# Two transformer layers on eight cores: the first layer's probabilities are normalised on GpSimd, its causal mask is added on VectorE, and its first layer norm runs by tiles

## The chip, the cores and the metric

The kernel runs on one Trainium2 chip, as one program on all 8 cores. Each core works on 2 of the 16 sequences and no data passes between the cores. A core has five engines that run beside each other and meet only at semaphores: TensorE (PE in the rows; its weight loads are PEld), VectorE (DVE), ScalarE (ACT), GpSimd (POOL) and SyncE (SP, which here only issues DMAs). Each engine works through its own instructions in program order. The metric is the time in microseconds (us) of the slowest core; a kernel's time is the median of its runs.

## What is computed

Two layers, each with attention and a gated feed-forward part side by side on the normalised input; inputs and outputs are float32. The change lies in the first layer's norm and attention:

```python
xn = _layernorm(x, axis=-1)                       # x: 16 sequences of 512 tokens, 128 wide
q = jnp.einsum('qdh,bcd->bhcq', Q, x) * sq        # 16 heads of 64; k and v alike
att = jnp.einsum('bhcq,bhCq->bhcC', q, k) / d_query
causal = jnp.arange(T)[:, None] >= jnp.arange(T)[None, :]
att = jnp.where(causal, att, -jnp.inf)
p = jax.nn.softmax(att, axis=-1)
y = jnp.einsum('bhcC,bhCv->bhcv', p, v)
z = jnp.einsum('dvh,bhcv->bcd', W, y) * (math.sqrt(d_embed / d_value) / num_heads)
```

The first feed-forward part adds silu(gate) * up to the sum, with 384 hidden units. The second layer has 16 heads of 8 with rotated queries and no mask, and a mixture of 8 experts. Neither is changed.

## The kernel before

A core holds its two sequences as tiles of 128 tokens, 4 to a sequence. Matmuls that need more than half precision use pairs of float16 halves, a high and a low one, so weights and activations are split: high = rounded value, low = value minus high. GpSimd does the splits of the weights.

**The first layer's attention** (class `Attention0`) goes over 16 units. A unit is one sequence and one pair of heads, and so 32 heads g = 2u + j in all, with u the unit and j the head of the pair. For each head:

1. TensorE multiplies queries and keys into three PSUM banks, by blocks of 128 query rows: block i has (i + 1) x 128 keys, so 512, 384, 256 and 128 columns, 1280 in all (`scores`, L736). A last matmul per block, of a 128x128 mask by an identity, adds the mask to the diagonal (L738).
2. VectorE takes the negated maximum of each row (`maxima`, L923, four instructions).
3. ScalarE takes the exponential with that bias, and the sums of the rows with it (`exponentials`, L842). Each such instruction is followed by one that reads the accumulated sum.
4. VectorE inverts the sums (L929) and scales the four blocks in SBUF by them, with one scalar per partition (`normalise`, L933); that raises `prob_ready`.
5. TensorE transposes the blocks in ten pieces, in three groups with a PSUM bank each (`turn`, L754); ScalarE copies them out (L853); TensorE weighs the values by them for both heads of the unit (`weigh_values`, L766). ScalarE and VectorE split the result (`y_high`, L861; `y_low`, L938), and TensorE projects it (`project_out`, L779).

The order on each engine is written by hand (`tensor_units`, `scalar_units`, `vector_units`) and interleaves neighbouring units. On TensorE a unit u is: scores of its head 0; projection out of unit u-2; transposes of head 1 of unit u-1; queries and keys of unit u+1; scores of its head 1; values weighed of unit u-1; transposes of its head 0; more queries and keys; values (`project_values`, L714). On VectorE it is: maxima of head 0, a low half (L914), the sum into x (L946), reciprocal and scaling of head 0, maxima of head 1, a low half, `y_low` of unit u-1, reciprocal and scaling of head 1.

**Beside it** (class `Beside`) run the first sequence's feed-forward part, norms and queries of layer 1, at fixed units. Of its matmuls the gates stand at the end of units 4 to 6 (ScalarE takes them), the ups (L1189) in units 5 to 7. GpSimd finishes the gate (L1270 adds one, L1272 multiplies), VectorE multiplies it by the up product (L1250), and that frees PSUM bank 7, which the third group of transposes of head 0 in the same unit needs.

**GpSimd** has its own list: splits of weights, the norm of the second sequence (L578, four tiles of 128x128 with two scalars per partition), the gates, the split of the experts' weights in 12 pieces (L391, L393), a norm of layer 1, and the rotation of its queries. Before most of these it waits for a given count of `prob_ready`, the tables `BEFORE_SPLIT` and `BEFORE_PIECE`, so that its work falls in a chosen head.

**The start.** SyncE loads the first sequence in one DMA. TensorE runs 56 matmuls whose result nobody reads (`warm_up`, L168), then transposes the normalised tiles (L585), then runs 24 more. VectorE computes statistics (L528) and the inverse root by bit tricks and three Newton steps (`Norm.step`), scales the tiles (L578), and with ScalarE splits the transposed result (L590, L595). That releases the first projections (L693).

## Time and profile before

| | us |
|---|---|
| median of 3 runs | 394.88 (394.53 to 395.72) |
| the profiled execution, its own time | 394.68 |
| its span, slowest core | 392.5 (cores: 390.7 to 392.5) |
| TensorE busy in the span | 364.9 (93%) |
| VectorE busy | 296.6 (76%) |
| ScalarE busy | 278.7 (71%) |
| GpSimd busy | 144.2 (37%) |

All rows are of the profiled execution. It took 2.2 us more than its span, and its time lies 0.2 us under the median. Busy times are averages over stages, so the shares of a stage are read from stretches of the span. A matmul's record runs from its start to the end of its result; matmuls overlap, so what one costs TensorE is read from the distance between starts. The first layer's attention takes the span from 14.6 us to 191.8 us, the start the time before, and layer 1 the time after.

### The profile page before, as it was taken

The page shows a single profiled execution, that of the slowest core. Times are in us where ns is not written, and L with a number is a line of the kernel's source. Part 1 is how long each engine was busy: PE and PEld are TensorE (multiplying, and loading weights), DVE is VectorE, ACT ScalarE, POOL GpSimd, SP SyncE. Part 2 cuts the span into 40 slices and gives each one's busy share as a digit, 9 for nine tenths or more (in the row PEclk, how much of TensorE's full clock was granted, in tenths as well). Part 3 has the DMA queues.
Part 4 walks back from the last instruction along what each step waited for, and adds up shares of the span by engine and source line. Part 5 has one row for each costly group of instructions (what it writes and reads, how often), then busy time and mean ns, then how long its engine had stood idle before and what let it go on. Part 6 is the DMA issues. An engine that isn't in the chain of part 4 may idle for free.

```text
span 392.5 us, 8456 instructions; the slowest of 8 cores (390.7 to 392.5 us)
## 1 busy us (share of the span) xinstructions
PE 364.9 (93%) x2978; PEld 212.4 (54%) x2978; DVE 296.6 (76%) x735; ACT 278.7 (71%) x637; POOL 144.2 (37%) x185
## 2 busy tenths in 40 slices
PE   5889999999999999999978797999999999999995
PEld 5546666676667667766635242333333326666663
DVE  3488898778887988887599979997677515565656
ACT  1359798999887889888746665767676765656562
POOL 5513443155331373453280656010000004565651
PEclk9699999999999999999999999999999999999999
DMA  5615555645444253331000000000000000001000
GB/s 132 196 43 121 126 135 129 134 114 126 109 106 108 52 117 81 67 82 42 2 0 2 0 2 2 1 0 2 0 3 0 2 0 2 3 0 29 2 2 27
DMA packets 15209, 20.57 MB, mean 52 GB/s; under 512 B 2752, under 2 KB 9152, under 8 KB 15168
## 3 DMA queue, kind: packets, MB, share of 16 engines
q1 hardware_dynamic: 15024, 19.78, 21.2%
q8 instruction: 24, 0.39, 0.5%
q10 hardware_dynamic: 144, 0.26, 0.4%
q14 instruction: 17, 0.14, 0.2%
HBM read 7.71 MB, written 0.52 MB: 21 GB/s over the span
## 4 chain that ended last, share of the span: by engine, by line
PE 69%; DVE 19%; ACT 4%; DMA 3%; issue 2%; SPq 2%; DVEq 0%; ACTq 0%
PE psum L1018 12%; PE psum L754 7%; DVE at_neg_max L1759 7%; PE psum L736 7%; PE psum L766 6%; PE psum L1571 6%; PE psum L1545 6%; PE psum L1029 5%; PE psum L1558 4%; PE psum L700 3%; PE psum L714 2%; PE psum L779 2%; DVE at_neg_max L923 2%; DVE at_prob L933 2%; ACT at_prob L842 2%
## 5 line engine op out<-in xcount | busy, mean ns | idle before, releaser
L1759 DVE TENSOR_REDUCE at_neg_max<-psum 128x1 f32<-128x512 f32 x128 | 83.4, 684 | 15.7 <-PE psum L1545 15.6
L1710 ACT ACTIVATE at_probT<-psum 128x1024 f32<-128x1024 f32 x64 | 62.6, 1022 | 28.4 <-PE psum L1558 28.0
L842 ACT ACTIVATE at_prob<-psum,at_neg_max 128x512 f32<-128x512 f32 (+3 forms) x128 | 65.8, 527 | 18.2 <-DVE at_neg_max L923 18.1
L923 DVE TENSOR_REDUCE at_neg_max<-psum 128x1 f32<-128x512 f32 (+3 forms) x128 | 53.8, 481 | 6.0 <-PE psum L738 5.8
L1545 PE MATMUL psum<-keys,qT 128*128 128x512 f16 x128 | 46.8, 384 | 8.4 <-DVE at_neg_max L1759 7.3
L1085 POOL TENSOR_TENSOR hidden_lo<-product,hidden_hi 128x512 f16<-128x512 f32 x33 | 37.6, 1160 | 39.4 <-ACT hidden_hi L1074 39.2
L736 PE MATMUL psum<-at_key,at_query 128*128 128x128 f16 (+7 forms) x256 | 46.1, 299 | 1.0 <-DMA at_key<-at_halves 0.7
L853 ACT ACTIVATE at_probT<-psum 128x512 f32<-128x512 f32 (+3 forms) x128 | 45.9, 464 | 0.2
L754 PE MATMUL psum<-ident,at_prob 128*128 128x128 f32 x320 | 41.4, 276 | 1.0 <-DVE at_prob L933 0.8
L933 DVE TENSOR_SCALAR at_prob<-at_prob,at_inv_total 128x128 f32<-128x128 f32 (+3 forms) x128 | 41.4, 386 | 1.1
L1558 PE MATMUL psum<-at_qmT,keys 128*128 128x512 f16 x128 | 37.8, 380 | 2.1 <-ACT at_qmT L1677 1.1
L766 PE MATMUL psum<-at_probT,at_val 128*64 128x512 f32 (+3 forms) x256 | 38.0, 439 | 0.5 <-ACT at_probT L853 0.4
L1545 PEld LDWEIGHTS psum<-keys,qT 128*128 128x128 f16 x128 | 11.5, 96 | 48.6 <-DVE at_neg_max L1759 43.9
L754 PEld LDWEIGHTS psum<-ident,at_prob 128*128 128x128 f32 x320 | 34.4, 141 | 4.1 <-issue 2.8
L1092 DVE TENSOR_TENSOR product<-act_gate,psum 128x512 f32<-128x512 f32 x35 | 24.0, 686 | 13.4 <-PE psum L1018 8.5
L1571 PE MATMUL psum<-at_probT,val 128*32 128x512 f32 x256 | 33.5, 603 | 0.0
L1055 ACT ACTIVATE act_gate<-psum 128x512 f32<-128x512 f32 x32 | 19.1, 597 | 18.8 <-PE psum L1018 18.6
L766 PEld LDWEIGHTS psum<-at_probT,at_val 128*64 128x64 f32 x256 | 17.0, 136 | 21.3 <-issue 16.9
L738 PE MATMUL psum<-causal,identb 128*128 128x128 bf16 x128 | 26.6, 220 | 0.0
L736 PEld LDWEIGHTS psum<-at_key,at_query 128*128 128x128 f16 (+1 forms) x256 | 20.1, 98 | 12.0 <-issue 1.1
L842 ACT ACTIVATION_READ_ACCUMULATOR at_prob<-psum,at_neg_max 128x1 f32 x128 | 26.1, 204 | 0.0
L1114 DVE SCALAR_TENSOR_TENSOR x<-psum,dense_w,x 128x128 f32<-128x128 f32 x64 | 18.0, 343 | 8.6 <-PE psum L1029 8.4
(240 smaller groups left out, 791.7 us busy)
## 6 DMA issues: line engine op xcount, KB each, us to landing
at_key<-at_halves SPq DMA_DIRECT2D x60, 128.0 KB, 2.4
at_query<-at_halves SPq DMA_DIRECT2D x60, 64.0 KB, 2.0
loaded_moe<-in_moe SPq DMA_DIRECT2D x4, 512.0 KB, 4.6
loaded_moe_down<-in_moe_down SPq DMA_DIRECT2D x2, 512.0 KB, 4.5
keys<-in_keys SPq DMA_DIRECT2D x4, 256.0 KB, 3.3
loaded_qk<-in_qk SPq DMA_DIRECT2D x3, 256.0 KB, 10.1
x<-in_L_attn_x SPq DMA_DIRECT2D x2, 256.0 KB, 7.1
loaded_v<-in_v SPq DMA_DIRECT2D x1, 512.0 KB, 3.5
```

The costliest lines, as they stand in the source:

```text
L736: pe.matmul(self.place[i], query[:, i * P:(i + 1) * P], key[:, 0:(i + 1) * P], start=n == 0, stop=False)
L754: mm = pe.transpose(bank[:, at + (i - kb) * P:at + (i - kb + 1) * P], self.prob[j][i][:, kb * P:(kb + 1) * P], self.c.ident[:, :])
L766: mm = pe.matmul(self.mix_bank[j * DQ:(j + 1) * DQ, kb * P:SEQ], self.val[:, kb, j * DQ:(j + 1) * DQ], self.probT[j][kb][:, :], start=kb = ...
L842: op = act.activation(self.prob[j][i][:, :], self.place[i], ACT.Exp, bias=self.neg_max[j][:, i:i + 1], accum_out=self.total[j][:, i:i + 1])
L923: op = dve.tensor_reduce(self.neg_max[j][:, i:i + 1], self.place[i], AX_X, ALU.max, negate=True)
L933: op = dve.tensor_scalar(prob, prob, self.inv_total[j][:, i:i + 1], None, ALU.mult)
L1018: mm = pe.matmul(bank, self.weights[w][:, e, m, k * P:(k + 1) * P], x[a], start=n == 0, stop=n == 2)
L1545: pe.matmul(self.max_bank[n % 2], self.qT[:, g, t * P:(t + 1) * P], self.c.keys[:, s, 0, :], start=True, stop=True).then_inc(self.max_scor ...
L1558: mm = pe.matmul(self.s_bank[half][:, n * SEQ:(n + 1) * SEQ], self.c.keys[:, s, 1, key * P:(key + 1) * P], self.qmT[group % 2][:, :], star ...
L1571: mm = pe.matmul(self.y_bank[s * STRIP:(s + 1) * STRIP, :], self.val[:, key, g * GH + s, :], self.probT[group % 2][:, s, key, :], start=ke ...
L1710: act.activation(self.probT[group % 2][:, s, 2 * half:2 * half + 2, :].rearrange("p k t -> p (k t)"), self.s_bank[half], ACT.Exp, scale=RO ...
L1759: dve.tensor_reduce(self.neg_max[group % 2][:, t, s:s + 1], self.max_bank[n % 2], AX_X, ALU.max, negate=True).then_inc(self.max_done, 1)
```

## The change

Three things change, and the order on GpSimd with them.

**The scaling moves.** VectorE keeps the reciprocal (`invert`). GpSimd scales the four blocks (`normalise`, with the inverted sum as the one scalar per partition, and a second factor of 1.0). GpSimd's list becomes a loop over the 32 heads: scale a head, then a fixed piece of other work (`gpsimd_behind`). The tables of counts are gone; a split's high and low half often stand behind different heads. The work behind the heads is the same as before, but all 12 pieces of the experts' weights now stand behind heads 8 to 19.

**The mask moves.** The mask matmuls go. The mask becomes a 128x512 tile, zero but in its last 128 columns, and VectorE adds its last (i + 1) x 128 columns to block i in the instruction that finds the maximum. That instruction writes the negated, masked scores back to PSUM, and the exponentials take them with a scale of -1.

**The first norm goes by tiles.** The first sequence is loaded in four DMAs, the statistics wait tile by tile, the inverse root has one step less, each transpose waits for its own tile, and the split of the result goes in two halves of 256 columns in two PSUM banks. The unused matmuls become 88 ahead and 14 behind.

```diff
-WARM_UP = (56, 24)
+WARM_UP = (88, 14)
...
-        c.causal = sb("causal", [P, P], BF16)
+        c.causal = sb("causal", [P, SEQ], BF16)
...
-            norm0.turn(pe, 0).then_inc(norm0.turned, 1)
+            norm0.first_turn(pe)
...
-            norm0.low_half(dve, 0, norm0.lo_done)
+            norm0.first_low(dve)
...
             pool.wait_ge(norm0.lo_done, 1)
-            w.split(pool, 0, w.FFN)
-            pool.wait_ge(at0.prob_ready, 5)
-            norm0.normalise(pool, 1)
-            w.split(pool, w.FFN, len(w.rest))
-            beside.gpsimd(pool)
-            w.split_pieces(pool, 2, 8)
-            c.norm1.newton(pool, 0)
-            c.norm1.normalise(pool, 0)
-            w.split_pieces(pool, 8, 12)
-            at1.gpsimd_first(pool)
+            w.split(pool, 0, 2)
+            for g in range(2 * UNITS):
+                at0.normalise(pool, g)
+                gpsimd_behind(pool, c, g)
...
+def gpsimd_behind(pool, c, g):
+    if g == 0:
+        w.split(pool, 2, 3)
+        w.high(pool, 3)
...
+    elif g == 9:
+        w.piece_low(pool, 1)
+        w.split_piece(pool, 2)
+    elif g in (10, 12, 14):
+        k = (g - 10) // 2
+        beside.raise_gate(pool, k)
+        w.piece_high(pool, 3 + k)
+    elif g in (11, 13, 15):
+        k = (g - 11) // 2
+        beside.split_hidden(pool, k)
+        w.piece_low(pool, 3 + k)
...
+    elif g == 26:
+        w.wait_constants(pool)
+        pool.wait_ge(at1.cleared, 2)
+        pool.wait_ge(beside.queries_taken, 1)
+        at1.turn_parts(pool, 0, H, at1.rotating, 0)
+    elif g == 27:
+        at1.add_parts(pool, 0, H, at1.rotating, 0)
+    elif g == 28:
+        at1.take_rest(pool, 0, H, at1.rotating, 0, at1.rotated_ready)
+    elif g == 29:
+        at1.copy_strip(pool, 0, 0, NG - 1)
+    elif g == 30:
+        at1.copy_strip(pool, 0, NG - 1, 1)
...
-        sp.dma_start(c.x[:, 0:NB, :], x[:, 0:NB, :]).then_inc(self.x_loaded[0], 16)
-        sp.wait_ge(self.x_loaded[0], 16)
+        for t in range(NB):
+            sp.dma_start(c.x[:, t, :], x[:, t, :]).then_inc(self.x_landed[t], 16)
+        for t in range(NB):
+            sp.wait_ge(self.x_landed[t], 16)
...
-    ROOT = 4 + 2
+    ROOT = 4 + 1
...
+    def first_low(self, dve):
+        (first, first_bank), (second, second_bank) = self.halves()
+        dve.wait_ge(self.first_hi, 1)
+        dve.tensor_tensor(self.c.xT[1][:, first], first_bank, self.c.xT[0][:, first], ALU.subtract)
+        dve.wait_ge(self.hi_done, 1)
+        dve.tensor_tensor(self.c.xT[1][:, second], second_bank, self.c.xT[0][:, second], ALU.subtract
+                          ).then_inc(self.lo_done, 1)
...
-                    pe.matmul(self.place[i], query[:, i * P:(i + 1) * P], key[:, 0:(i + 1) * P],
-                              start=n == 0, stop=False)
-                mm = pe.matmul(self.place[i][:, i * P:(i + 1) * P], c.identb[:, :], c.causal[:, :],
-                               start=False, stop=True)
+                    mm = pe.matmul(self.place[i], query[:, i * P:(i + 1) * P], key[:, 0:(i + 1) * P],
+                                   start=n == 0, stop=n == len(products) - 1)
...
             op = act.activation(self.prob[j][i][:, :], self.place[i], ACT.Exp, bias=self.neg_max[j][:, i:i + 1],
-                                accum_out=self.total[j][:, i:i + 1])
+                                scale=-1.0, accum_out=self.total[j][:, i:i + 1])
...
-                op = dve.tensor_reduce(self.neg_max[j][:, i:i + 1], self.place[i], AX_X, ALU.max, negate=True)
+                mask = self.c.causal[:, SEQ - (i + 1) * P:SEQ]
+                op = dve.tensor_tensor_reduce(out=self.place[i], in0=self.place[i], in1=mask, scale=-1.0, scalar=-MASKED,
+                                              op0=ALU.add, op1=ALU.min, accum_out=self.neg_max[j][:, i:i + 1])
...
-    def normalise(self, dve, unit, j):
+    def invert(self, dve, unit, j):
         g = 2 * unit.number + j
         dve.wait_ge(self.exp_done, 3 * (g + 1))
         dve.reciprocal(self.inv_total[j][:, :], self.total[j][:, :]).then_inc(self.sums_inverted, 1)
-        dve.wait_ge(self.sums_inverted, g + 1)
+
+    def normalise(self, pool, g):
+        j = g % 2
+        pool.wait_ge(self.sums_inverted, g + 1)
         for i in range(NB):
             prob = self.prob[j][i][:, :]
-            op = dve.tensor_scalar(prob, prob, self.inv_total[j][:, i:i + 1], None, ALU.mult)
+            op = pool.tensor_scalar(prob, prob, self.inv_total[j][:, i:i + 1], 1.0, ALU.mult, ALU.mult)
         op.then_inc(self.prob_ready, 1)
```

On GpSimd, the first gate of `Beside` and its neighbours, in the order before (act_gate is the gate, hidden the split product, moe the experts' weights; the wait is for a semaphore):

```order
L1270 TENSOR_SCALAR act_gate<-act_gate 128x512 [waits beside_gate_taken]
L1272 TENSOR_TENSOR act_gate<-act_gate 128x512 [waits beside_curve_raised]
L1274 TENSOR_SCALAR hidden_0_hi<-product 128x512 [waits beside_product_ready]
L1276 TENSOR_TENSOR hidden_0_lo<-product,hidden_0_hi 128x512 [waits beside_hi_done]
L391 TENSOR_SCALAR moe_hi<-loaded_moe 128x512 [waits at0_prob_ready,w_moe0_loaded]
L393 TENSOR_TENSOR moe_lo<-loaded_moe,moe_hi 128x512 [waits w_piece_hi]
```

and now, with the scaling of head 10 (unit 5, head 0) ahead of the gate and that of head 11 behind it:

```order
L1038 TENSOR_SCALAR at_prob_0<-at_prob_0,at_inv_total 128x128 [waits at0_sums_inverted]
L1038 TENSOR_SCALAR at_prob_1<-at_prob_1,at_inv_total 128x256
L1038 TENSOR_SCALAR at_prob_2<-at_prob_2,at_inv_total 128x384
L1038 TENSOR_SCALAR at_prob_3<-at_prob_3,at_inv_total 128x512
L1372 TENSOR_SCALAR act_gate<-act_gate 128x512 [waits beside_gate_taken]
L1374 TENSOR_TENSOR act_gate<-act_gate 128x512 [waits beside_curve_raised]
L454 TENSOR_SCALAR moe_hi<-loaded_moe 128x512 [waits w_moe1_loaded]
```

The gate, which waited for ScalarE alone, now also stands behind VectorE's reciprocal of head 10 and four scalings.

On VectorE, the middle of a unit before: reciprocal and scaling of head 0, then the maxima of head 1 and a low half:

```order
L929 RECIPROCAL at_inv_total<-at_total 128x4 [waits at0_exp_done]
L933 TENSOR_SCALAR at_prob_0<-at_prob_0,at_inv_total 128x128 [waits at0_sums_inverted]
L933 TENSOR_SCALAR at_prob_1<-at_prob_1,at_inv_total 128x256
L933 TENSOR_SCALAR at_prob_2<-at_prob_2,at_inv_total 128x384
L933 TENSOR_SCALAR at_prob_3<-at_prob_3,at_inv_total 128x512
L923 TENSOR_REDUCE at_neg_max<-psum 128x1 [waits at0_s_ready] x2
L923 TENSOR_REDUCE at_neg_max<-psum 128x1
L923 TENSOR_REDUCE at_neg_max<-psum 128x1 [waits at0_s_ready]
L914 SCALAR_TENSOR_TENSOR at_halves<-psum,at_halves 128x512 [waits at0_hi_done]
```

and now (each mask-and-maximum is an instruction over the block and one that reads the accumulated minimum):

```order
L1031 RECIPROCAL at_inv_total<-at_total 128x4 [waits at0_exp_done]
L1024 ISA psum,at_neg_max<-psum,causal 128x512 [waits at0_s_ready]
L1024 ISA at_neg_max 128x1
L1024 ISA psum,at_neg_max<-psum,causal 128x384 [waits at0_s_ready]
L1024 ISA at_neg_max 128x1
L1024 ISA psum,at_neg_max<-psum,causal 128x128
L1024 ISA at_neg_max 128x1
L1024 ISA psum,at_neg_max<-psum,causal 128x256 [waits at0_s_ready]
```

The four scalings are gone from between the reciprocal and the next head's maxima, and four accumulator reads stand between the maxima.

## Rows read from the trace of the kernel before

**Rows 1.** The page's first part: busy us, share of span, instructions per engine.

```profile
PE 364.9 (93%) x2978; PEld 212.4 (54%) x2978; DVE 296.6 (76%) x735; ACT 278.7 (71%) x637; POOL 144.2 (37%) x185
```

**Rows 2.** Stretches: length, then PE, PEld, DVE, ACT, POOL busy (instructions), granted clock, DMA.

```profile
24.90:131.30 106.40, 103.28 (x927) 71.63 (x927) 90.13 (x242) 92.31 (x283) 40.34 (x48) 1.00 0.50 116
131.30:191.80 60.50, 58.41 (x547) 41.15 (x545) 49.07 (x135) 53.09 (x163) 25.87 (x35) 1.00 0.32 71
```

**Rows 3.** Timeline of TensorE in unit 7: start, length, engine, line, instruction, count.

```profile
95.86 0.22 PE L738 MATMUL psum<-causal,identb 128*128 128x128 bf16 x1
95.92 0.22 PE L779 MATMUL psum<-W_hi,at_yT_hi 128*128 128x128 f16 x1
...
96.59 0.61 PE L754 MATMUL psum<-ident,at_prob 128*128 128x128 f32 x4
```

**Rows 4.** Timeline of VectorE about the same place.

```profile
92.85 0.17 DVE L929 RECIPROCAL at_inv_total<-at_total 128x4 f32<-128x4 f32 x1
...
95.30 1.69 DVE L923 TENSOR_REDUCE at_neg_max<-psum 128x1 f32<-128x512 f32 x4 [0.94 <-PE psum L738]
```

**Rows 5.** Groups by line and form: busy us, mean ns; idle before them.

```profile
L1092 DVE TENSOR_TENSOR product<-act_gate,psum 128x512 f32<-128x512 f32 x35 | 24.0, 686 | 13.4 <-PE psum L1018 8.5 <-ACT act_gate L1055 4.9
...
L842 ACT ACTIVATION_READ_ACCUMULATOR at_prob<-psum,at_neg_max 128x1 f32 x128 | 26.1, 204 | 0.0
```

**Rows 6.** Timeline of GpSimd: the second sequence's norm, two scalars per partition.

```profile
46.40 3.14 POOL L578 TENSOR_SCALAR norm_normed<-x,norm_means,norm_rstd 128x128 f32<-128x128 f32 x4 [3.75 <-DVE at_prob L933]
```

**Rows 7.** Groups of GpSimd by line and form: splits, with constants as scalars.

```profile
L393 POOL TENSOR_TENSOR moe_lo<-loaded_moe,moe_hi 128x512 f16<-128x512 f32 x8 | 9.3, 1159 | 0.7
...
L391 POOL TENSOR_SCALAR moe_hi<-loaded_moe 128x512 f16<-128x512 f32 x8 | 5.0, 619 | 21.6 <-DVE at_prob L933 21.6
...
L480 POOL TENSOR_SCALAR VT_hi<-loaded_v 128x1024 f16<-128x1024 f32 x1 | 1.0, 1049 | 7.3 <-DVE xT_lo L595 7.3
```

**Rows 8.** Timeline: the first reciprocal, the last scaling, the first matmul behind it.

```profile
24.91 0.17 DVE L929 RECIPROCAL at_inv_total<-at_total 128x4 f32<-128x4 f32 x1
...
188.44 1.27 DVE L933 TENSOR_SCALAR at_prob<-at_prob,at_inv_total 128x128 f32<-128x128 f32 x4
...
191.82 0.38 PE L1018 MATMUL psum<-xT_hi,ffn_hi 128*128 128x512 f16 x1
```

**Rows 9.** Timeline of unit 5: GpSimd's gate, VectorE's reciprocal and product.

```profile
74.30 1.27 POOL L1272 TENSOR_TENSOR act_gate<-act_gate 128x512 f32<-128x512 f32 x1
...
75.88 0.18 DVE L929 RECIPROCAL at_inv_total<-at_total 128x4 f32<-128x4 f32 x1
...
79.47 0.67 DVE L1250 TENSOR_TENSOR product<-act_gate,psum 128x512 f32<-128x512 f32 x1
...
81.05 0.69 DVE L938 TENSOR_TENSOR at_yT_lo<-psum,at_yT_hi 128x512 f16<-128x512 f32 x1 [0.90 <-ACT at_yT_hi L861]
```

**Rows 10.** Timeline of the start, VectorE and TensorE.

```profile
2.27 5.46 PE L168 MATMUL psum<-identb 128*128 128x128 bf16 x56 [2.27 <-POOL identb L464]
5.84 0.87 DVE L528 BATCH_NORM_STATS2 norm_stats<-x 128x6 f32<-128x128 f32 x4 [5.84 <-DMA x<-in_L_attn_x]
...
9.81 1.11 DVE L578 TENSOR_SCALAR norm_normed<-x,norm_means,norm_rstd 128x128 f32<-128x128 f32 x4
10.84 0.68 DVE L451 TENSOR_TENSOR QK_lo<-loaded_qk,QK_hi 128x512 f16<-128x512 f32 x1
...
12.76 0.69 DVE L595 TENSOR_TENSOR xT_lo<-psum,xT_hi 128x512 f16<-128x512 f32 x1 [1.24 <-ACT xT_hi L590]
14.58 0.64 PE L693 MATMUL psum<-xT_hi,QK_hi 128*64 128x512 f16 x1
...
17.12 0.38 PE L693 MATMUL psum<-xT_hi,QK_hi 128*64 128x512 f16 x1
...
18.20 0.38 PE L693 MATMUL psum<-xT_hi,QK_lo 128*64 128x512 f16 x1
```

**Rows 11.** One stretch of the start, columns as in rows 2: TensorE's granted clock.

```profile
13.00:14.00 1.00, 1.00 (x12) 1.00 (x10) 0.45 (x1) 0.00 (x0) 0.46 (x1) 0.50 1.07 316
```

More of the change, by code:

```diff
@@ L237, in _ @@
             w.high_half(act)
[L238 removed]
+            norm0.first_high(act)
             at0.scalar_first(act)
@@ L323, in _ @@
                     experts.low(pool, u, k)
+def gpsimd_behind(pool, c, g):
+    w, norm0, norm1, beside, at1 = c.weights, c.norm0, c.norm1, c.beside, c.attention1
+    if g == 0:
+        w.split(pool, 2, 3)
+        w.high(pool, 3)
+    elif g == 1:
+        w.low(pool, 3)
+        w.high(pool, 4)
+    elif g == 2:
+        w.low(pool, 4)
+        w.high(pool, 5)
+    elif g == 3:
+        w.low(pool, 5)
+        w.scale_ffn(pool)
+    elif g == 4:
+        norm0.normalise(pool, 1, range(0, 3))
+    elif g == 5:
+        norm0.normalise(pool, 1, range(3, NB))
+        w.high(pool, 6)
+    elif g == 6:
+        w.low(pool, 6)
+        w.high(pool, 7)
+    elif g == 7:
+        w.low(pool, 7)
+        w.split(pool, 8, 10)
+    elif g == 8:
+        w.split_piece(pool, 0)
+        w.piece_high(pool, 1)
+    elif g == 9:
[9 more added lines that the diff above has]
+        w.piece_low(pool, 3 + k)
+    elif g == 16:
+        w.split_piece(pool, 6)
+        w.piece_high(pool, 7)
+    elif g == 17:
+        w.piece_low(pool, 7)
+        w.split_piece(pool, 8)
+    elif g == 18:
+        w.split_piece(pool, 9)
+        w.piece_high(pool, 10)
+    elif g == 19:
+        w.piece_low(pool, 10)
+        w.split_piece(pool, 11)
+    elif g == 21:
+        norm1.newton(pool, 0)
+    elif g == 22:
+        norm1.normalise(pool, 0, range(0, 3))
+    elif g == 23:
+        norm1.normalise(pool, 0, range(3, NB))
+    elif g == 26:
[11 more added lines that the diff above has]
+        at1.copy_strip(pool, 0, NG - 1, 1)
 class Weights:
@@ L571, in newton, with normalise @@
             done += 4
-    def normalise(self, eng, b):
+    def normalise(self, eng, b, tiles=range(NB)):
         c = self.c
```

198 lines of the change are left out of this document (106 added, 92 removed).

## The prediction

> **What bounds the kernel now.** I read the page's busy shares first, then stretches, then one unit's timeline, then the start. TensorE is busy 93% of the span [rows 1]. In the two stretches of the first layer's attention, from the first reciprocal at 24.9 us to 131.3 (20 heads), and from there to the first matmul of the next part at 191.8 (11 heads and the end) [rows 2, 8], TensorE has 103.3 of 106.4 us and 58.4 of 60.5. So a head takes 5.3 us, and TensorE is what bounds it. ScalarE is next, 92.3 of 106.4; VectorE has 90.1, GpSimd 40.3. Work taken from TensorE can shorten this layer; work taken from VectorE alone cannot, unless somebody waits for it; and GpSimd has room, but not without end: 106.4 - 40.3 = 66 us for 20 heads, 3.3 us a head.
>
> **The masks leave TensorE.** A mask matmul starts at 95.86, the next matmul at 95.92; the twelve of the same width behind it take 0.67 to 96.59, 0.056 each [rows 3]. Its record says 0.22, but that is its way through the array; what it costs is 0.056. There are four a head: 80 x 0.056 = 4.5 us in the first stretch, 44 x 0.056 = 2.5 in the second, if TensorE stays the bound.
>
> **The mask on VectorE.** No row shows that instruction. An operation over 128x512 with one input in PSUM and one in SBUF takes 0.686 us [rows 5]; the four maxima of a head take 1.69 in a row [rows 4]. I take the masking at the same 1.69, plus four reads of the accumulator: between nothing (hidden under the next one) and what ScalarE pays, 0.204 each [rows 5], so 0 to 0.8 a head. Against it the four scalings go, 1.27 [rows 8]. So VectorE gets no longer. Its reads delay the exponentials by some 0.1 us; ScalarE has 14 us of air in 106. I count nothing; the Trainium skill (VectorE: DVE Perf Modes, Two Vector instructions with no wait between them) says that an operation that writes its accumulator out is two instructions, and the order of the new kernel shows them, though no run here shows the price.
>
> **The scaling on GpSimd** is the term that decides; call it T, for the 1280 columns of a head. GpSimd's splits with constants give the slope: 512 columns in 0.619, 1024 in 1.049 [rows 7], so 0.84 ns a column and 0.189 us an instruction. At 128 columns that would be 0.297. The one row with scalars per partition takes 3.14 / 4 = 0.785 for 128 columns, with two of them [rows 6]. So two scalars cost 0.49 more. The new instruction has one, and a constant.
> - Below: the scalar costs nothing. T = 4 x 0.189 + 1280 x 0.00084 = 1.83.
> - Above: one costs as much as two. T = 4 x (0.189 + 0.488) + 1.075 = 3.78. Farther up, the extra may grow with the columns; then T is 4.3 (half of it) to 6.7 (all).
> - Taken: half of it, once an instruction, T = 4 x (0.189 + 0.244) + 1.075 = 2.8, as that row is the only one near.
>
> GpSimd in the first stretch then has 20 x 2.8 = 56 us, and what it had, 40.3, and five pieces of experts' weights that came later before, 5 x (0.619 + 1.159) = 8.9 [rows 2, 7]: 105.2 us. That is more than the 101.9 that TensorE would need, so **GpSimd takes over as the bound**, and gives back the mask's gain.
>
> To it comes a wait. In units 5 to 7 the gate of the feed-forward part now stands behind a scaling in GpSimd's queue. Before, the gate was done at 75.57, ahead of the reciprocal at 75.88, and VectorE's product came at 79.47, 3.4 us behind that reciprocal's end [rows 9]. Now it comes 2.8 + 0.62 + 1.27 = 4.7 us behind it. Behind the product VectorE's queue holds `y_low` (0.69) and the next reciprocal, for which GpSimd waits, with one split of 0.62 to do meanwhile; and TensorE's third group of transposes needs PSUM bank 7, which the product frees. I price it at 0.67 + 0.69 + 0.2 + hand-overs - 0.62, about 1.1 us a unit, 3.3 in three.
>
> Against it, slack: a head's transposes started 3.57 us after its reciprocal's end (93.02 to 96.59, [rows 3, 4]), so T = 2.8 leaves about 0.7 before TensorE stands. First stretch: 105.2 + 3.3 - 0.7 = 107.8 against 106.4, **+1.4**.
>
> Second stretch: GpSimd has 11 x 2.8 = 30.8, and 25.9 - 8.9 = 17.0 [rows 2], 47.8 in 60.5, so it does not bound as a whole. TensorE loses 2.5 us. But the slack of 0.7 was read in a unit with an up product, three matmuls of 0.216 each (17.12 to 18.20 are five steps, [rows 10]) that the units here lack; less four masks it is about -0.2, and the rotation of the queries sits close behind heads 26 to 29. I give back 1.5. At the end, head 31's scaling has nothing beside it: 2.8 - 1.27 = 1.5 more. Sum **+0.5**.
>
> **The start.** The statistics took 0.87 for four tiles behind one DMA [rows 10]. By tiles, three are done when the last lands, if it lands at 5.84 as the whole did: -0.6. One step less of the 15 between 6.71 and 9.81: -0.2. The scaling then starts at 9.0 and ends at 10.1; the weights' low half (0.68) and the two halves of the low split (about 0.4 each) stand behind it on VectorE, ending at 11.5, where it was 12.76 + 0.69 = 13.45. The projections waited longer still, to 14.58, behind 24 unused matmuls. Now 14 of them end at 11.2, and the projections can start at 11.6: -3.0. TensorE's granted clock stood at 0.50, 1.2 GHz, from 13 to 14 [rows 11], after it had been idle from 7.73 to 10.98. The first six projections took 2.54 us, 0.42 each, the later ones 0.216 [rows 10]. The 32 added matmuls fill the idle time (at the 0.0975 of the first 56 they end at 10.8, at 0.056 at 9.5), so I expect the full clock: -1.2. Together **-4.2**, with ends of -2.5 (the clock falls all the same, the last tile lands half a us later) and -4.5.
>
> Sum: 394.7 - 4.2 + 1.4 + 0.5 = **392.4**, made against the profiled execution's 394.7, 0.2 under the median. What a measurement here can tell from no change is about 0.3%, 1.2 us.
>
> **Rivals.**
> - *The scalar costs little* (T from 1.83 to 2.3). For it: with constants GpSimd's rate is that of its splits, and nothing says that the extra is not mostly the second scalar or the subtraction. Then GpSimd needs at most 46 + 49.2 + 3.3 = 98.5 in the first stretch, TensorE bounds at 101.9, units 5 to 7 keep about 1 us, and the second stretch gains about 1.5: 394.7 - 4.2 - 3.5 - 1.5 = 385.5. The Trainium skill (GPSIMD Engine Reference, Engine selection) holds an elementwise operation with one input to be roughly at line rate on GpSimd, the scaling's case; by that T is near this lower end and the time 385, but rows 6 speak against it, and the page says nothing of scalars per partition.
> - *One scalar costs what two do* (T near 3.8), the other side. For it: whatever is set up for scalars may be set up once. GpSimd then has 75.6 + 49.2 + 3.3 = 128 in the first stretch, +21.7, and in the second all slack is gone, some 0.8 us a head, 8 in all: 394.7 - 4.2 + 21.7 + 8 = 420. Halfway, T = 3.3: +12 and +4, 406.5. The point from which it decides: 0.1 us of T is worth 2 us in the first stretch and 0.8 in the second, so the gain of 2.3 is gone at T = 2.9. Against it: two reads, one for each scalar, are the plainer reason for the 0.49.
> - *VectorE's new instruction runs at half rate.* It would hold the exponentials up by 1.7 us a head, of which ScalarE's and TensorE's air hides 0.7: 32 x 1.0 more, near 420. Rows 5 speak against it.
> - *The change does not do what it says* only for the start: the masks do leave TensorE in the order; the clock may still fall.
>
> **How the numbers follow.** First rival 0.29 (385 to 388), the forecast 0.40 (T from 2.5 to 2.9; 388 to 397), second 0.26 (397 to 425 and up), third 0.05. Under 393.5 lie the first rival and 0.25 of the forecast: faster 0.54. Within 0.3%: 0.10. Slower: 0.05 of the forecast, the other two, 0.36. The range from 384 to 410 takes in the first rival but for 0.02, the forecast, and the second up to T = 3.4, about half of it: 0.8.
>
> **What would show it.** Right: the four scalings of a head take 2.8 us on GpSimd; GpSimd is over 9 tenths busy from 21 to 125 us and TensorE waits for the scaling ahead of transposes; the product in units 5 to 7 comes over 4 us behind the reciprocal; the first projections start near 11.6 at the full clock. Wrong: T under 2.4, and TensorE 10 of 10 in units without such waits; or over 3, with TensorE's waits in every unit. A row of 0.8 us for a 512-column block would mean that the extra does not grow with columns; one over 1.5, that it does.

## The result and the profile after

The changed kernel takes 390.33 us (389.79 to 390.63, 4 runs) against 395.15 (394.53 to 395.72) for the kernel before beside it: a ratio of 0.988, 95% interval 0.986 to 0.990, so 4.8 us less. Here and below, runs in which the cores of one die show a lower granted clock and a longer time than those of the other are left out of the medians. The profiled execution has a span of 388.6 us on its slowest core, core 5; that of the kernel before was core 0.

The page's first part, which answers to [rows 1]:

```profile
PE 360.1 (93%) x2872; PEld 204.4 (53%) x2872; DVE 263.6 (68%) x732; ACT 281.5 (72%) x638; POOL 208.2 (54%) x313
```

TensorE's busy time fell by 4.8 us and VectorE's by 33, and GpSimd's rose by 64. The table has the same two stretches as [rows 2], from the first reciprocal to that of head 20, and from there to the first matmul of the next part (length, then PE, PEld, DVE, ACT, POOL busy, granted clock, DMA):

```profile
22.24:128.77 106.53, 101.87 (x846) 67.39 (x846) 70.31 (x240) 93.77 (x283) 89.05 (x138) 0.98 0.49 115
128.77:188.12 59.35, 56.49 (x504) 38.53 (x502) 35.98 (x130) 54.42 (x164) 41.00 (x73) 1.00 0.33 72
```

The first stretch is as long as before (106.53 and 106.40 us), though 80 mask matmuls have left TensorE; the second, with 44 fewer, is 1.2 us shorter. So on these two cores most of the gain lies ahead of the first reciprocal, at 22.24 where it was at 24.91 [rows 8].

GpSimd by line and form, columns as in rows 7: the scaling with one scalar per partition, and the norm with two:

```profile
L1038 POOL TENSOR_SCALAR at_prob<-at_prob,at_inv_total 128x512 f32<-128x512 f32 x32 | 22.2, 693 | 0.0
L1038 POOL TENSOR_SCALAR at_prob<-at_prob,at_inv_total 128x384 f32<-128x384 f32 x32 | 18.7, 585 | 0.0
L1038 POOL TENSOR_SCALAR at_prob<-at_prob,at_inv_total 128x256 f32<-128x256 f32 x32 | 15.3, 478 | 0.0
L1038 POOL TENSOR_SCALAR at_prob<-at_prob,at_inv_total 128x128 f32<-128x128 f32 x32 | 11.9, 371 | 36.2 <-DVE at_inv_total L1031 36.2
L653 POOL TENSOR_SCALAR norm_normed<-x,norm_means,norm_rstd 128x128 f32<-128x128 f32 x12 | 9.4, 789 | 0.1
```

128 columns more cost 0.107 us, the slope of the splits [rows 7], and the rest of one is 0.264 against their 0.189. So one scalar costs about 0.075 us, where 0.244 was forecast. The timeline of unit 6 on GpSimd shows T, the four together, as 2.05 us, with the gate behind it:

```profile
84.73 2.05 POOL L1038 TENSOR_SCALAR at_prob<-at_prob,at_inv_total 128x128 f32<-128x128 f32 x4 [0.52 <-DVE at_inv_total L1031]
86.75 0.62 POOL L1372 TENSOR_SCALAR act_gate<-act_gate 128x512 f32<-128x512 f32 x1
87.45 1.27 POOL L1374 TENSOR_TENSOR act_gate<-act_gate 128x512 f32<-128x512 f32 x1
```

The mask on VectorE, by line and form: the block of 512 columns takes 697 ns, where the plain maximum took 686, and the accumulator read has a record of its own.

```profile
L1024 DVE CUSTOM_DVE_ANT_0 psum<-psum,causal 128x512 f32<-128x512 f32 x32 | 22.3, 697 | 33.6 <-PE psum L836 33.6
L1024 DVE DVE_READ_ACCUMULATOR2_ANT at_neg_max<- 128x1 f32 x128 | 18.1, 142 | 0.0
```

Half rate is ruled out. The read starts together with the next block (both at 160.28 in one unit), so most of its 142 ns is hidden. Yet the four of a head hold VectorE for 1.77 us to the start of its next instruction (159.66 to 161.43), where four plain maxima take 1.60 (158.28 to 159.88 in the run below with the masks back on TensorE).

### What now sets a unit's time

A unit without work beside it (unit 13 here, from the reciprocal of head 26 to that of head 28) takes 9.86 us, 9.92 in the start-alone kernel below. The timeline shows one such round on ScalarE, TensorE and VectorE; lines in between are left out at the dots:

```profile
158.85 1.42 ACT L951 ACTIVATE at_probT<-psum 128x512 f32<-128x512 f32 x4
...
160.32 2.37 PE L864 MATMUL psum<-at_probT,at_val 128*64 128x512 f32 x16
162.63 1.31 PE L852 MATMUL psum<-ident,at_prob 128*128 128x128 f32 x10
163.78 0.38 PE L802 MATMUL psum<-xT_hi,QK_hi 128*128 128x512 f16 x1
...
164.42 0.22 PE L816 MATMUL psum<-VT_hi,xT_hi 128*128 128x128 f16 x1
...
165.09 1.25 PE L836 MATMUL psum<-at_key,at_query 128*128 128x512 f16 x8
...
165.73 0.70 DVE L1024 CUSTOM_DVE_ANT_0 psum<-psum,causal 128x512 f32<-128x512 f32 x1 [1.58 <-PE psum L836]
...
166.58 0.69 ACT L940 ACTIVATE at_prob<-psum,at_neg_max 128x512 f32<-128x512 f32 x1 [0.69 <-DVE at_neg_max L1024]
...
167.34 0.58 ACT L940 ACTIVATE at_prob<-psum,at_neg_max 128x384 f32<-128x384 f32 x1
...
168.71 0.60 ACT L951 ACTIVATE at_probT<-psum 128x512 f32<-128x512 f32 x1
```

Read it as a ring. ScalarE's copies of the transposes end at 160.27; values are weighed from 160.32; transposes, projections, values and scores follow on TensorE without a gap; VectorE needs the first block of these scores, ScalarE its maximum, and behind the exponentials come the next copies. From start to start: 1.47 + 2.31 + 1.15 + 0.64 + 0.67 + 0.64 + 0.85 + 2.13 = 9.86 us. Each link waits for the one before. TensorE's own work in a unit is shorter: it stands 0.20 us between the scores from 159.03 and the weighing, and 0.23 between the transposes from 166.85 and 168.23, so 9.43. ScalarE waits 0.69. The scaling is no link. In units 5 and 6 two groups of the feed-forward part's matmuls (0.75 and 0.65 us) stand in the same ring, and 9.86 + 1.40 = 11.26 is what these units take.

I call this theory L (the loop). The ring was read only after the first four of the runs below. They were set up with a cruder theory A: the start gives most of the gain, no other engine is in the way, and ScalarE comes up as the bound once the masks are gone. Its rivals are S, that ScalarE's total work bounds (what A became); G, that GpSimd's queue took the gain of the masks; rival T, that TensorE still bounds (not the time T of the scaling); and V, that the masking on VectorE took it.

### The profile page after: what moved, and what is told of

It reads as the page before. It is cut to its first block, busy times and chain, and to the rows that moved or that the text cites. A ratio compares the mean times of both kernels' runs of the same rounds, so it can differ in the third digit from the quotient of the medians.

```text
span 388.6 us, 8353 instructions; the slowest of 8 cores (385.6 to 388.6 us)
## 1 busy us (share of the span) xinstructions
PE 360.1 (93%) x2872; PEld 204.4 (53%) x2872; DVE 263.6 (68%) x732; ACT 281.5 (72%) x638; POOL 208.2 (54%) x313
## 4 chain that ended last, share of the span: by engine, by line
PE 69%; DVE 15%; ACT 9%; issue 3%; DMA 1%; POOL 1%; SPq 0%; DVEq 0%; ACTq 0%
PE psum L1123 12%; PE psum L864 9%; PE psum L852 8%; DVE at_neg_max L1862 7%; PE psum L1674 6%; PE psum L1648 6%; PE psum L1134 5%; PE psum L836 5%; PE psum L1661 4%; ACT at_probT L951 4%; PE psum L802 3%; ACT at_prob L940 3%; PE psum L816 3%; PE psum L877 2%; DVE psum L1024 2%
## 5 line engine op out<-in xcount | busy, mean ns | idle before, releaser
L1038 POOL TENSOR_SCALAR at_prob<-at_prob,at_inv_total 128x128 f32<-128x128 f32 (+3 forms) x128 | 65.7, 532 | 36.2 <-DVE at_inv_total L1031 36.2
L1024 DVE CUSTOM_DVE_ANT_0 psum<-psum,causal 128x512 f32<-128x512 f32 (+3 forms) x128 | 59.0, 523 | 33.6 <-PE psum L836 33.6
L940 ACT ACTIVATE at_prob<-psum,at_neg_max 128x512 f32<-128x512 f32 (+3 forms) x128 | 66.8, 545 | 11.4 <-DVE at_neg_max L1024 11.4
L836 PE MATMUL psum<-at_key,at_query 128*128 128x128 f16 (+7 forms) x256 | 41.3, 301 | 0.4 <-ACT at_prob L940 0.4
L1648 PEld LDWEIGHTS psum<-keys,qT 128*128 128x128 f16 x128 | 11.5, 96 | 48.4 <-DVE at_neg_max L1862 43.7
L836 PEld LDWEIGHTS psum<-at_key,at_query 128*128 128x128 f16 (+1 forms) x256 | 21.8, 98 | 17.7 <-ACT at_prob L940 1.2
L940 ACT ACTIVATION_READ_ACCUMULATOR at_prob<-psum,at_neg_max 128x1 f32 x128 | 28.1, 220 | 0.0
L1877 POOL CAST packed_max<-at_neg_max 128x8 f16<-128x8 f32 x8 | 1.8, 220 | 48.1 <-DVE at_neg_max L1862 48.1
L1123 PE MATMUL psum<-xT_hi,moe_hi 128*128 128x512 f16 x64 | 24.3, 379 | 0.0
```

The lines of the kernel that those rows point to most:

```text
L836: mm = pe.matmul(self.place[i], query[:, i * P:(i + 1) * P], key[:, 0:(i + 1) * P], start=n == 0, stop=n == len(products) - 1)
L940: op = act.activation(self.prob[j][i][:, :], self.place[i], ACT.Exp, bias=self.neg_max[j][:, i:i + 1], scale=-1.0, accum_out=self.total[j] ...
L1024: op = dve.tensor_tensor_reduce(out=self.place[i], in0=self.place[i], in1=mask, scale=-1.0, scalar=-MASKED, op0=ALU.add, op1=ALU.min, accu ...
L1038: op = pool.tensor_scalar(prob, prob, self.inv_total[j][:, i:i + 1], 1.0, ALU.mult, ALU.mult)
L1123: mm = pe.matmul(bank, self.weights[w][:, e, m, k * P:(k + 1) * P], x[a], start=n == 0, stop=n == 2)
L1648: pe.matmul(self.max_bank[n % 2], self.qT[:, g, t * P:(t + 1) * P], self.c.keys[:, s, 0, :], start=True, stop=True).then_inc(self.max_scor ...
```

## The experiments

Units are compared by the distance between reciprocals of neighbouring even heads. "Plain" units are those without work beside them, units 8, 11 and 13 in the changed kernel. Dots in the code mark lines left out.

**The start alone** (the kernel before, with only the first norm's change):

```diff
-WARM_UP = (56, 24)
+WARM_UP = (88, 14)
...
-            norm0.turn(pe, 0).then_inc(norm0.turned, 1)
+            norm0.first_turn(pe)
...
-            norm0.low_half(dve, 0, norm0.lo_done)
+            norm0.first_low(dve)
...
```

> The kernel before with only the first norm by tiles (four loads, split in halves, one step less, 88 and 14 unused matmuls); masks stay on TensorE, scaling on VectorE. Theory A (the start gives most of the gain, attention little, since ScalarE comes up as the bound once the masks are gone): 2.5 to 3.0 us under before, about 392.3. Rival (the start gave only the 2.0 us by which the first projections come earlier, the rest is attention): about 393.2. The step of the prediction, 4.2 us: 391.0.

It takes 390.83 us against 395.08, ratio 0.989 (0.987 to 0.991): 4.25 less, the prediction's 4.2 to the tenth, more than I then expected. The whole rest of the change is worth the 0.50 us between 390.83 and 390.33, no more than a measurement tells apart here.

**The masks back on TensorE**, scaling on GpSimd:

```diff
...
-                op = dve.tensor_tensor_reduce(out=self.place[i], in0=self.place[i], in1=mask, scale=-1.0, scalar=-MASKED,
-                                              op0=ALU.add, op1=ALU.min, accum_out=self.neg_max[j][:, i:i + 1])
+                op = dve.tensor_reduce(self.neg_max[j][:, i:i + 1], self.place[i], AX_X, ALU.max, negate=True)
```

> The changed kernel with the four mask matmuls a head back on TensorE, the plain maxima on VectorE and the exponentials without a scale. A: TensorE and ScalarE lie within 0.1 us a unit of each other, so TensorE's 7 us of masks cost only about 2: 392.0 to 393.0. Rival T (TensorE is still what bounds): the whole 7 us come back, 397. Rival V (VectorE's masking holds the exponentials up and took the gain): no slower than the changed kernel, 390 or less.

It takes 390.30 us, ratio 0.989 (0.987 to 0.990): the same as with the masks gone. A plain unit takes 9.90 us, and TensorE is busy in all of it, 9.70 of 9.86 in the changed kernel:

```profile
157.52:167.42 9.90, 9.90 (x92) 7.00 (x90) 6.12 (x14) 9.09 (x29) 8.96 (x13) 1.00 0.38 81
```

With masks TensorE needs 9.43 + 8 x 0.056 = 9.88 us; without them the loop takes 9.86. The 0.45 us taken from TensorE buys 0.04. That is where the masks' 7 us went. Rival T falls, and so does A's 392 to 393. The number is V's too (390 or less), and V is right in part. The 9.90 here is TensorE's total and not the loop. The timelines of VectorE and of ScalarE show the loop's links with plain maxima:

```profile
164.46 1.69 DVE L1025 TENSOR_REDUCE at_neg_max<-psum 128x1 f32<-128x512 f32 x4 [1.63 <-PE psum L838]
165.24 0.69 ACT L942 ACTIVATE at_prob<-psum,at_neg_max 128x512 f32<-128x512 f32 x1 [0.68 <-DVE at_neg_max L1025]
...
165.92 0.57 ACT L942 ACTIVATE at_prob<-psum,at_neg_max 128x384 f32<-128x384 f32 x1
...
167.27 0.99 ACT L953 ACTIVATE at_probT<-psum 128x512 f32<-128x512 f32 x2
```

From the maximum to the first exponential it is 0.78 us, 0.85 in the changed kernel; from there to the copies 2.03, where the changed kernel's 2.13 has the second exponential waiting for the masked maxima of its group (0.76 behind the first, 0.68 here). So masking on VectorE makes the loop about 0.17 us longer in each unit. Without it the loop would take some 9.69, an estimate from these rows, and the masks' going would be worth 0.2 a unit and not 0.04; no run tested that. In units 5 and 6, where TensorE's total with masks is 11.19, the loop's 11.26 is even the longer of the two.

**The scaling back on VectorE**, masks on VectorE:

```diff
-                at0.normalise(pool, g)
+                pool.wait_ge(at0.prob_ready, g + 1)
...
         dve.reciprocal(self.inv_total[j][:, :], self.total[j][:, :]).then_inc(self.sums_inverted, 1)
+        self.normalise(dve, g)
...
```

> The changed kernel with the four scalings of a head back on VectorE behind the reciprocal; GpSimd waits for them at the same places of its list. A (neither VectorE nor GpSimd bounds): within 1.5 us of the changed kernel's 390.3, a little under it, since the first and the last head are ready 0.8 us earlier each: 389 to 390. Rival G (GpSimd's queue took the gain of the masks): 385 to 387. Rival (VectorE in order: head 1's maxima wait 1.27 us behind head 0's scaling): 394 or more.

It takes 393.42 us, ratio 0.996 (0.995 to 0.998), and 10.2 us a plain unit. A was wrong, G too; the third expectation has the direction and came near. VectorE's timeline has the reason:

```profile
172.18 0.18 DVE L1031 RECIPROCAL at_inv_total<-at_total 128x4 f32<-128x4 f32 x1
172.39 1.28 DVE L1039 TENSOR_SCALAR at_prob<-at_prob,at_inv_total 128x128 f32<-128x128 f32 x4
173.58 0.69 DVE L1024 CUSTOM_DVE_ANT_0 psum<-psum,causal 128x512 f32<-128x512 f32 x1
```

Head 1's scores start at 172.21 (and the changed kernel's maximum follows them by 0.64); here the maximum stands behind the scaling and starts at 173.58, and ScalarE waits 0.48 us for it. So the four versions read, in us:

| | scaling on VectorE | scaling on GpSimd |
|---|---|---|
| masks on TensorE | 390.83 | 390.30 |
| masks on VectorE | 393.42 | 390.33 |

All four have the new start; the first, the start alone, also has the old order on GpSimd. The mask's move gains nothing in either column; beside a scaling on VectorE it costs 2.6.

**A second scalar**, a column of ones, in two and in all four scalings:

```diff
...
-            op = pool.tensor_scalar(prob, prob, self.inv_total[j][:, i:i + 1], 1.0, ALU.mult, ALU.mult)
+            second = self.ones[:, 0:1] if i in (0, 1) else 1.0
+            op = pool.tensor_scalar(prob, prob, self.inv_total[j][:, i:i + 1], second, ALU.mult, ALU.mult)
```

> The changed kernel with a second scalar per partition (a column of ones) in the two smaller of the four scalings: two scalars took 0.789 us at 128 columns where one takes 0.371, so T should go from 2.05 to about 2.9 us, the prediction's value. A: GpSimd gets 17 us more in the first 20 heads, 106 of 106.5, and becomes the bound there: 393 to 395. By the prediction's sum with the measured start: 393.5 to 394. Rival (GpSimd's waits for reciprocals give way first, TensorE never waits): 390 to 391.

> The changed kernel with a second scalar per partition (ones) in all four scalings of a head: T from 2.05 to about 3.7 us, the prediction's rival on the other side. GpSimd then has 20 x 3.7 + 49 = 123 us in the first 20 heads, for which the changed kernel takes 106.5. By the prediction's rate of 2 us for 0.1 of T above the break-even of 2.9: about 410 to 420. Theory L (a loop through ScalarE and TensorE sets a unit's 9.86 us; the scaling lies beside it until GpSimd has no idle time left): nothing in the second stretch, the overflow of the first, 123 - 106 = 17, so about 405 to 407.

They take 390.25 and 390.91 us. The experiment missed its size and so taught something else (all four, by line and form):

```profile
L1042 POOL TENSOR_SCALAR at_prob<-at_prob,at_inv_total,at_ones 128x128 f32<-128x128 f32 x32 | 14.5, 452 | 26.0 <-DVE at_inv_total L1034 25.7
```

A second scalar costs 0.08 us (452 against 371), not 0.42, so T went only to 2.20 and 2.39. The norm's 0.789 for the same 128 columns has other reasons than its scalars; which (the subtraction, or a destination that is not the source), no run tells.

**A longer scaling**: the largest block first, and once more by 1.0 at the end.

```diff
-        for i in range(NB):
+        for i in (3, 0, 1, 2):
...
+        pool.wait_ge(self.largest_scaled, g + 1)
+        pool.tensor_scalar(largest, largest, 1.0, 1.0, ALU.mult, ALU.mult).then_inc(self.prob_ready, 1)
```

> The changed kernel with the largest block scaled first and, behind the other three, once more by 1.0: T from 2.05 to about 2.75 us, near the prediction's 2.8. By the prediction's step (GpSimd then bounds the first 20 heads, and the slack is used up in the second stretch): +1.4 and +0.5 against before where T = 2.05 would give -3.5 and -1.5, so 7 us slower than the changed kernel, 397. Theory L (the scaling stands 1.5 us clear of head 0's transposes and 0.8 of head 1's; GpSimd in the first 20 heads has 89 + 14 = 103 of 106.5): 0.5 in each of three units with a gate and under 1 elsewhere, 391 to 393.

T is 2.64 us (80.83 to 83.47), the time 394.11, ratio 0.9985 (0.997 to 0.9998): 3.8 slower than the changed kernel, between the two forecasts. Units 8 and 13 stay at 9.86. The time is lost where GpSimd's list is full: 12.24 and 11.70 us in units 5 and 6 for 11.26, 10.60 in unit 1 for 9.96, 10.45 in unit 11 for 9.86. TensorE's waits for the scaling, over the whole span (in all, times, longest):

```profile
PE psum L853 <- POOL at_prob L1044: 7.0, 8, 3.0
```

in place of the changed kernel's

```profile
PE psum L852 <- POOL at_prob L1038: 3.2, 2, 2.4
```

They are 3.8 us longer in total, much as the time is. So GpSimd can hold the others up, as the prediction had it, but unit by unit and not by its total (96.7 of 106 us busy from 22 to 128).

**ScalarE's copy of the values on VectorE**, ahead of head 0's maxima:

```diff
-                self.copy_values(act, unit - 1)
                 self.c.beside.scalar(act, u - 1, 1)
...
+            if exists(unit - 1):
+                self.copy_values(dve, unit - 1)
             self.maxima(dve, unit, 0)
```

> The changed kernel with ScalarE's copy of the values (0.60 us a unit) moved to VectorE, ahead of head 0's maxima. Theory L (the loop: first exponential of head 0, exponentials, copies of the other head's transposes, weighing, transposes, projections, values, scores, first maximum, 9.86 us a unit; ScalarE waits 0.69 us in it right behind that copy): the copy lies in ScalarE's wait, so nothing or, as the maximum starts a little later, up to 2 us slower: 390 to 392.5. Theory S (ScalarE's total work bounds): 0.41 to 0.6 us a unit less until TensorE's 9.45 bounds, 384 to 385.

It takes 391.14 us, plain units 10.02. ScalarE lost 9 us of work and nothing became faster, since the copy had lain in its wait; and the maximum, a link, starts 0.81 us behind its scores, where the changed kernel has 0.64. S falls.

**One more ScalarE instruction** behind each head's exponentials:

```diff
...
         op.then_inc(self.exp_done, 1)
+        if k == len(self.SHARE) - 1 and g < 2 * UNITS - 1:
+            act.activation(self.unused[:, 8 * g:8 * g + 8], self.c.ident[:, 0:8], ACT.Copy)
```

> The changed kernel with one unused ScalarE instruction (8 columns, about 0.2 us or less) behind the exponentials of every head. Theory L: the one behind head 0 lies in the loop, the one behind head 1 in ScalarE's wait of 0.69 us: 16 x 0.2 = 3.2 slower, 393.0 to 393.8. Theory S (ScalarE's total): 32 x 0.2 = 6.4, 396.5. If TensorE's total bounds: 390.3 to 391.

It takes 391.76 us, 1.43 more. I had its size wrong:

```profile
169.79 0.21 ACT L942 ACTIVATION_READ_ACCUMULATOR at_prob<-psum,at_neg_max 128x1 f32 x1
169.88 0.21 ACT L946 ACTIVATE at_unused<-ident 128x8 f32<-128x8 f32 x1
169.98 1.42 ACT L955 ACTIVATE at_probT<-psum 128x512 f32<-128x512 f32 x4
```

The new instruction, the second line, has 0.21 us on record, but the next starts 0.10 behind it. Two stand in a unit, and a plain unit grew by 0.09, to 9.95: one of the two counts, and 16 x 0.09 = 1.4. With S it would be 0.2 a unit, with rival T nothing. This is L's number.

**The loop shortened**: scores of the next head 0 ahead of the values, the copy of the values on VectorE.

```diff
             self.scores(pe, unit, 0)
-            if exists(unit - 2):
-                self.project_out(pe, unit - 2)
             if exists(unit - 1):
+                self.project_values(pe, unit - 1)
                 for k in range(len(self.TURNS)):
                     self.turn(pe, unit - 1, 1, k)
+            if exists(unit - 2):
+                self.project_out(pe, unit - 2)
...
```

> The changed kernel with TensorE's scores of the next head 0 ahead of the values (0.67 us), the other head's transposes ahead of the projection out, and the copy of the values on VectorE behind head 0's maxima. Theory L: the loop gets 0.67 us shorter, so TensorE's own 9.45 us become the bound in plain units: 0.3 to 0.4 us in each of some 12 units, 385 to 387. Theory S would give the 0.6 us of ScalarE that moved as well, so about the same; it differs from L in the run that moves the copy alone. If TensorE's total bounds already: 390.

It takes 391.31 us: a miss. Plain units came to 9.82 only, for the scaling had become a link (TensorE's transposes waited 0.20 for it), and units 5 and 6 went to 11.57, where the projection out waited for VectorE's copy (0.2 each time).

**The waits that looked costly**: gates a head earlier on GpSimd, first and last head's scaling on VectorE.

```diff
+        beside.raise_gate(pool, 0)
     elif g in (10, 12, 14):
         k = (g - 10) // 2
-        beside.raise_gate(pool, k)
...
+        if k + 1 < NHID:
+            beside.raise_gate(pool, k + 1)
...
+        if g in self.ON_VECTOR:
+            self.normalise(dve, g)
...
```

> The changed kernel with GpSimd's gates one head earlier (behind the work of heads 9, 11 and 13 in place of 10, 12 and 14), and the scaling of the first and the last head on VectorE. By the waits of the trace: VectorE's product waits 1.2 us for the gate in each of three units, and TensorE 2.4 for the first head's scaling and 0.9 for the last's, of which VectorE's 1.27 us in place of 2.05 give back 0.8 each: 387.0 to 388.5, if those waits are in the loop; 390 if they are hidden.

It takes 389.36 us, ratio 0.986 (0.985 to 0.988). Units 5 and 6 stay at 11.26, so the 1.2 us that VectorE waited there three times lay beside the path. Of the 1.0 us under the changed kernel, none can come from these units; the two ratios' intervals overlap, so that it comes from the first and the last head, which were changed too, is not shown.

**The shorter loop and these moves together**, with the reciprocal of head 1 ahead of its low half and the copy of the values between the maxima:

> As the run before it, and with the loop shortened in the ten units without a gate or queries: scores of the next head 0 ahead of the values, the other head's transposes ahead of the projection out, the copy of the values on VectorE between its maxima, the reciprocal ahead of the low half. Theory L: 9.45 to 9.7 us in place of 9.86 in these units, so 1.5 to 4 us under the run before it: 384 to 387. If TensorE's total already bounds: equal to it.

Its two runs took 388.09 and 388.67 us. Plain units take 9.64, units 5 and 6 11.60. The values stayed where they were in the six units with a gate or queries, but their copy, the transposes and the projection out had moved there too. The last version leaves all of these as they were in those six units:

```diff
+            if exists(unit - 1) and u - 1 not in self.VALUES_FIRST:
+                self.project_values(pe, unit - 1)
+                for k in range(len(self.TURNS)):
+                    self.turn(pe, unit - 1, 1, k)
             if exists(unit - 2):
                 self.project_out(pe, unit - 2)
...
```

> The version before it with the shorter loop only where it paid: in units 4, 5, 6, 12, 14 and 15 the values, their copy on ScalarE and the projection out stand as in the changed kernel; in the other ten the scores of the next head 0 come ahead of the values, and VectorE copies these. In the profile of the version before it plain units took 9.64 us against 9.86, and the units with a gate 11.60 against 11.26, where TensorE stood for VectorE's copy. Theory L: both at the lower of the two, so some 0.34 x 3 + 0.3 x 2 less than its 386.3 us span and 388.1 us single run: 386 to 387 us. If TensorE's total bounds: 389 as without the shorter loop.

It takes 386.78 us, ratio 0.980 (0.978 to 0.981): 3.5 less than the changed kernel, 8.3 less than before, and 2.6 less than the run with the moved waits alone. Units 8 and 11 take 9.64 and units 5 and 6 11.26, both the lower of the two. An order on the same engines gives the masks' gain in part, which taking work from TensorE had not. It takes both: 9.64 lies under the 9.88 that TensorE needs with masks. The order with the masks left on TensorE was not run. What is left between 9.64 and 9.43 is TensorE standing 0.17 us ahead of queries and keys, for VectorE's low half behind the maxima, and 0.09 ahead of the weighing; whether that can go is open.

## Why the prediction came near, point by point

The time came out 2.1 us from the 392.4 forecast, but the gain was 4.8 us where 2.3 was forecast, and what bounds the kernel was not what the prediction said.

**The start, forecast -4.2: right in size.** Alone it measured -4.25; that it meets to the tenth is luck. The projections began at 12.61 on the profiled core and at 11.5 to 12.6 on the eight, later than the 11.6 forecast. In the mean of the eight cores of the start-alone kernel they begin 2.7 us earlier (14.54 to 11.86) where 3.0 was forecast, and the clock gives 0.6 (the first six projections take 1.92 before, 1.32 there) where 1.2 was read from core 0; another 0.6 comes in the first two units, for which the sum had no term. In the changed kernel the full clock was there on seven cores; the slowest is the exception (0.50 is 1.2 GHz). Two of them from 12 to 14 and from 14 to 16 us, columns as in rows 2; core 6, then core 5:

```profile
12.00:14.00 2.00, 1.85 (x13) 0.94 (x11) 0.45 (x3) 0.60 (x2) 1.40 (x2) 1.00 0.91 253
14.00:16.00 2.00, 1.90 (x9) 0.74 (x8) 2.00 (x4) 1.76 (x3) 2.00 (x2) 1.00 0.99 356
...
12.00:14.00 2.00, 2.00 (x13) 0.98 (x10) 0.55 (x2) 0.09 (x1) 1.27 (x2) 0.54 0.93 243
14.00:16.00 2.00, 2.00 (x7) 0.82 (x6) 0.68 (x1) 1.18 (x2) 2.00 (x2) 0.61 0.95 298
```

On core 5 TensorE was idle from 8.96 to 10.57, ahead of the transposes, and its first projections run at the half clock, 0.43 apart, as in [rows 11]; on core 6 it was busy 1.40 of the 1.5 us from 9.00 to 10.50. Two times differ between the cores: the last tile's statistics start from 5.90 to 7.01 us, and the 88 matmuls end from 8.95 to 10.34. On core 5 the first is late and the second early; on the other seven TensorE is idle for 1.15 us or less between the 88 and the transposes.

**T = 2.8: the first step that failed.** It measured 2.05, and the first rival had it (1.83 to 2.3). The step halved the extra of [rows 6] as the price of one scalar; the runs with two showed that most of that extra was never the scalars'. The Trainium skill (GPSIMD Engine Reference, Engine selection) holds an elementwise operation with one input to be about at line rate on GpSimd. At 693 ns for 512 columns, 1.4 times the 481 that VectorE's scaling took before, the trace agrees only roughly, but lies nearer to it than to the row I went by.

**"TensorE is what bounds it": the second, and the larger.** The step read the next bound from busy totals: TensorE 103.3, then ScalarE 92.3. Work off TensorE was to count until 101.9. But the ring, with the masking on VectorE in it, takes 9.86 us a unit, 0.06 below the 9.92 that was there, and no engine's total shows it. So the first rival, right on T, missed its time of 385.5 by 4.8. Taking 0.45 us a unit from TensorE gave 0.04, while the order of the links gave 0.2. The Trainium skill (Perfetto Trace Analysis, Identifying the Most-Contended Engine) says to optimise the engine with the highest occupancy first, but holds matmul busy time to be no good measure for TensorE. The runs bear the exception out: TensorE was busy 93%, and that share did not say what its work was worth.

**GpSimd as the bound, +1.4 and +0.5.** At the measured T it does not bound (85.6 of the 104 us from 21 to 125, where over 9 tenths was forecast): the start aside, the change gave -0.50 and not +1.9. The prediction's sum put 6.9 us between its first rival and T = 2.8; where T was made 2.64, it cost 3.8. The break-even with the kernel before came sooner: with T = 2.64 the whole gain of the start is nearly used up (394.11 against 394.9), where the forecast was T = 2.9.

**The gate's wait, 3.3 in three units.** The waits came, 1.2 us each, at the place forecast; but moving them away gave nothing in those units. A wait that was predicted rightly was not on the path.

**The mask on VectorE counted at nothing: the third.** The delay was forecast well, some 0.1 us on the exponentials, and measured 0.07 and 0.10 at the first two; but the step set it against ScalarE's 14 us of air, and it lies in the ring, where it counts in each unit. Beside a scaling on VectorE the mask's move costs 2.6 us in all.

**The end, 1.5:** TensorE waited 0.87 for the last scaling, as T is 2.05.

**Not forecast: the first unit,** where nothing covers the scaling of head 0. TensorE waits 2.4 us for it, and on seven of the eight cores the granted clock falls to 0.50 in that wait or behind it. Columns as in rows 2; core 1, then core 3:

```profile
22.00:24.00 2.00, 0.79 (x7) 0.79 (x8) 1.93 (x10) 2.00 (x9) 1.92 (x4) 1.00 0.41 88
24.00:28.00 4.00, 3.26 (x31) 2.25 (x30) 2.78 (x9) 3.26 (x9) 4.00 (x7) 1.00 0.66 129
...
22.00:24.00 2.00, 1.20 (x6) 1.20 (x7) 1.93 (x6) 1.55 (x8) 1.92 (x4) 0.50 0.35 81
24.00:28.00 4.00, 4.00 (x23) 2.84 (x22) 0.68 (x2) 2.29 (x6) 4.00 (x7) 0.50 0.71 136
```

From the reciprocal of head 0 to that of head 2 core 1, at the full clock, takes 8.82 us (20.83 to 29.65), core 3 at the half clock 11.16 (20.42 to 31.58); the mean of the eight cores is 10.45, with the start alone 9.08. It is the clock that costs: core 1 has the same wait, and its 8.82 is what the start alone takes at the full clock (8.79, on the four of its cores that keep it). With the first scaling on VectorE (the run with the moved waits) TensorE waited 1.5 to 2.0 us, and the clock fell on all eight cores, so the wait for GpSimd is not shown to be what lets it fall. The heads behind give it back: from there to the next part 155.5 us in the mean, against 157.0. So part of the start's gain is lost in the first unit and part of the attention's gain pays for it. Unused matmuls in that wait were not tried.

The number came near by luck: two errors met, in opposite directions, T too long and the masks' gain too large.

## What to carry to other kernels

Before taking work from the busiest engine, follow one steady round across the engines, link by link, and add it up, with what the move itself adds to a link; if that ring is nearly as long as the engine's own time, only an order that shortens the ring pays. Busy totals and waits can both mislead: a wait of 1.2 us in each of three units was worth nothing, and an instruction of 0.1 us in the ring counted in full. A cost inferred from one far row (two scalars, a subtraction, another destination) should be split before it decides a bound.

## What the runs showed of the hardware that was not expected

The half clock in or behind a wait of 2.4 us in the first unit, on seven cores and not on the eighth, was not in the forecast; it cost core 3 some 2.3 us against core 1. A second scalar per partition costs GpSimd 0.08 us an instruction, whatever the width (371 to 452 ns at 128 columns, 693 to 777 at 512), while the norm's instruction with two takes 789 at 128. A ScalarE instruction over 8 columns has a record of 0.21 us and delays the next by 0.10. The mask-and-maximum with its PSUM output is as fast as the plain maximum within 2% at 512 columns, 19% slower at 128 (332 against 280 ns); the four of a head hold VectorE 1.77 us in place of 1.60.
